# Attention on one core: the products with v for two units at a time

**Trace summary.** One profiled execution on the slowest core, in us unless ns is written; L12 is line 12 of the kernel. 1 busy time (PEld: TensorE's weight loads), 2 busy tenths in 40 slices (PEclk: granted clock), 3 DMA queues, 4 the chain that ended last, 5 costly groups with the idle time before them and its releaser, 6 DMA issues. The chain is left out here.

```text
span 1182.8 us, 21523 instructions
## 1 busy us (share of the span) xinstructions
PE 1071.7 (91%) x6008; PEld 459.5 (39%) x6008; DVE 878.4 (74%) x1853; ACT 756.3 (64%) x1471; POOL 262.4 (22%) x225
## 2 busy tenths in 40 slices
PE   4899999999999999999999999999996997679970
PEld 1123333333333333343333334333322565567650
DVE  4878788887888787888888788888842569983116
ACT  2057778776877778687877878777775653124324
POOL 3101102020202012020202102020000013768655
PEclk9999999998999999999999999999998899889995
DMA  4704251433324151523424251432000830023246
GB/s 134 224 20 136 74 149 56 128 104 78 120 60 137 43 163 57 139 84 96 122 59 135 78 145 51 129 101 71 11 2 0 249 116 1 1 65 90 26 86 216
DMA packets 91672, 110.96 MB, mean 94 GB/s; under 512 B 10321, under 2 KB 80209, under 8 KB 86993
## 3 DMA queue, kind: packets, MB, share of 16 engines
q1 hardware_dynamic: 86608, 103.36, 30.7%
q0 software_dynamic: 4992, 6.82, 3.0%
HBM read 57.53 MB, written 51.84 MB: 92 GB/s over the span
## 5 line engine op out<-in xcount | busy, mean ns | idle before, releaser
L565 DVE TENSOR_REDUCE neg_max<-max_ps 128x1 f32<-128x512 f32 x1024 | 656.5, 682 | 157.8 <-PE max_ps L349 157.6
L444 ACT ACTIVATE probs<-exp_ps 128x512 f32<-128x512 f32 x1024 | 542.7, 604 | 204.4 <-PE exp_ps L364 193.4
L349 PE MATMUL max_ps<-k_stack,q_stack 72*128 72x512 bf16 x1024 | 362.7, 394 | 5.9 <-DMA k_stack<-qk_rows 5.1
L364 PE MATMUL exp_ps<-q_stack,k_stack 75*128 75x512 bf16 x1024 | 352.2, 386 | 10.2 <-ACT probs L444 10.2
L375 PE MATMUL pv_ps<-probs,v_ones 128*32 128x512 f32 x2048 | 275.5, 610 | 4.6 <-ACT out_raw L497 2.9
L364 PEld LDWEIGHTS exp_ps<-q_stack,k_stack 75*128 75x128 bf16 x1024 | 99.2, 98 | 372.7 <-ACT probs L444 287.3
L243 POOL TENSOR_TENSOR rest<-whole,part 128x512 f32<-128x512 f32 x32 | 36.9, 1153 | 580.0 <-ACT whole L459 580.0
L349 PEld LDWEIGHTS max_ps<-k_stack,q_stack 72*128 72x128 bf16 x1024 | 99.7, 97 | 96.1 <-DVE neg_max L565 30.9
L1135 ACT ACTIVATE hidden<-h_ps,fb_sb 128x512 f32<-128x512 f32 x64 | 43.7, 688 | 45.5 <-PE h_ps L981 45.5
L375 PEld LDWEIGHTS pv_ps<-probs,v_ones 128*32 128x32 f32 x2048 | 40.6, 108 | 79.1 <-ACT probs L444 32.6
L981 PE MATMUL h_ps<-x1T,fw_sb 128*128 128x512 f32 x128 | 66.6, 650 | 0.7 <-ACT x1T L1116 0.7
(11 more groups left out here) (163 smaller groups left out, 844.8 us busy)
## 6 DMA issues: line engine op xcount, KB each, us to landing
qk_rows<-part SPq DMA_DIRECT2D x96, 384.0 KB, 3.9
q_stack<-qk_rows SPq DMA_DIRECT2D x32, 576.0 KB
k_stack<-qk_rows SPq DMA_DIRECT2D x32, 576.0 KB
x_stage<-in_L_attn_x POOLq DMA_DIRECT2D x16, 256.0 KB, 4.3
z<-in_L_attn_x SPq DMA_DIRECT2D x16, 256.0 KB, 8.3
x_rows<-z SPq DMA_DIRECT2D x16, 256.0 KB, 2.4
sum_rows<-z SPq DMA_DIRECT2D x16, 256.0 KB, 2.8
z<-sum_rows SPq DMA_DIRECT2D x16, 256.0 KB, 5.9
```

The costliest lines, as they stand in the source:

```text
L349: nc.tensor.matmul(max_ps[:, n % BANKS, :], q_stack[c][0:QK_ROWS, h, t * P:(t + 1) * P], k_stack[c][0:QK_ROWS, h, :], start=True, stop=Tru ...
L364: nc.tensor.matmul(exp_ps[:, n % BANKS, :], k_stack[c][0:ROWS, h, t * P:(t + 1) * P], q_stack[c][0:ROWS, h, :], start=True, stop=True).the ...
L444: nc.scalar.activation(probs[u % 2][:, j, :], exp_ps[:, n % BANKS, :], ACT.Exp, scale=SCALE).then_inc(exp_done, 1)
L565: nc.vector.tensor_reduce(neg_max[h // HALF][:, h % HALF, t:t + 1], max_ps[:, (ST * h + t) % BANKS, :], AX.X, ALU.max, negate=True).then_i ...
```

**Starting point.**

- median of 3 runs: 1180.23 us (1176.9 to 1180.76)
- profiled execution, its own time: 1184.51 us
- profiled execution, span: 1182.8 us
- mean granted TensorE clock: 0.965
- TensorE busy: 1071.7 us, 91%
- VectorE busy: 878.4 us, 74%
- ScalarE busy: 756.3 us, 64%
- GpSimd busy: 262.4 us, 22%
- idle of TensorE before the scores for the exponentials: 10.2 us
- idle of TensorE before the scores for the maxima: 5.9 us

**Reference program.**

```python
# x: (16, 512, 128) float32, 16 heads of 8
qkv = jnp.einsum('bse,ef->bsf', x, w_qkv)
q, k, v = ...                                  # (b, h, s, d) each
scores = jnp.einsum('bhsd,bhtd->bhst', q, k) * scale
attn = jax.nn.softmax(scores, axis=-1)
out = jnp.einsum('bhst,bhtd->bhsd', attn, v)
out = out.transpose(0, 2, 1, 3).reshape(b, s, e)
x = _layernorm(x + jnp.einsum('bse,ef->bsf', out, w_out), axis=-1)
x = _layernorm(x + ffn(x), axis=-1)            # 8 experts, top 2
```

**Change tried.** The products with v are issued at even units only, for the two units before. The probabilities are kept in four buffers, and ScalarE's wait for a free one moves accordingly.

```diff
+BURST = 2
...
-    probs = [sb(f"probs{i}", [P, GROUP, S], F32) for i in range(2)]
+    probs = [sb(f"probs{i}", [P, GROUP, S], F32) for i in range(2 * BURST)]
...
                 mm = nc.tensor.matmul(pv_ps[VW * j:VW * (j + 1), :], v_ones[v_slot][:, t, g * GROUP + j, :],
-                                      probs[u % 2][:, j, :], start=(t == 0), stop=(t == ST - 1))
+                                      probs[u % (2 * BURST)][:, j, :], start=(t == 0), stop=(t == ST - 1))
...
-                if u > 0:
-                    pv(b, c, u - 1)
-                elif known is None or known > 0:
-                    pv(b - 1, 1 - c, UNITS - 1)
+                if u % BURST == 0:
+                    for back in range(BURST, 0, -1):
+                        if u > 0:
+                            pv(b, c, u - back)
+                        elif known is None or known > 0:
+                            pv(b - 1, 1 - c, UNITS - back)
...
-        pv(BATCH - 1, 1, UNITS - 1)
+        for back in range(BURST, 0, -1):
+            pv(BATCH - 1, 1, UNITS - back)
...
-            if 0 in heads and (not isinstance(b, int) or 16 * b + u >= 2):
-                act.wait_ge(pv_done, 16 * b + u - 1)
+            if 0 in heads and (not isinstance(b, int) or 16 * b + u >= 2 * BURST):
+                act.wait_ge(pv_done, 16 * b + u - 2 * BURST + 1)
...
-                nc.scalar.activation(probs[u % 2][:, j, :], exp_ps[:, n % BANKS, :], ACT.Exp,
+                nc.scalar.activation(probs[u % (2 * BURST)][:, j, :], exp_ps[:, n % BANKS, :], ACT.Exp,
                                      scale=SCALE).then_inc(exp_done, 1)
```

**Outcome.** Slower: a run takes 5.3% more time than it did.

| | before | after |
|---|---|---|
| median | 1180.49 us (4 runs, 1176.9 to 1180.77) | 1241.82 us (4 runs, 1238.66 to 1246.57) |
| ratio to before, 95% interval | | 1.053 [1.0483, 1.0578] |
| span of the profiled execution | 1182.8 us | 1243.2 us |
| mean granted TensorE clock | 0.965 | 0.960 |
| attention, first score for the exponentials to last product with v | 843.3 us | 904.8 us |

The change costs 61 us, all of it in the attention stage. The lengths of stages are taken from the starts of TensorE's matrix products in the two traces.

What follows compares the result with a forecast made beforehand. The prediction took TensorE, 9 tenths busy, to bound the attention stage, with slack on VectorE and ScalarE. From 1180 us it took off 15 saved and added 25 of waits for banks: 1190 us, range 1169 to 1208.

Steps and rivals of the forecast that it cites:

- Saved by pairs: Attention, products with v: about 0.1 us of entry into and exit from the narrow form saved per pair, 128 times, 13 us.
- The wait on out_raw: Attention stage: this wait of 2.9 us should go as well, making the saving about 15 us together.
- The two pairs of units with nothing between them: Scores of units 13 to 14 and 15 to 0: TensorE waits for banks, losing about 0.7 and 0.5 us.
- Pairs of units with a side product between them: Bank wanted 1 us later; only pairs with two ScalarE copies or an awaited VectorE normalisation lose 0.1 to 0.3 us each.
- 25 of 32 us: Bank waits in attention: 2 us a batch over 16 batches, +32 us, of which 25 taken as likely because stalls overlap.
- The rival in the prediction: Attention: only two bare pairs lose (+14 us), 0.125 us saved per pair (-16), 4.6 us idle gone: 1173 us; chance of faster 0.26.

**Why the prediction was right in its direction and wrong in its size.**

The prediction was 1190 us, 10 us slower, range 1169 to 1208. Measured were 1241.8 us, 61 us slower. The main cause is the one that it named, waits of TensorE for banks that their readers have not yet emptied, but these waits cost 5.0 us more a batch where 2.0 were forecast, and a second cost was not in the sum.

The main cause outright: the changed kernel issues two blocks of scores with at most a short side product between them. TensorE writes a block of eight tiles in 1.75 us; ScalarE needs about 2.0 us for its four tiles and VectorE 2.5, and each has three banks. With a pair of products with v only behind every second block, the readers have arrears at the second block, and TensorE waits 5.4 us a batch against 0.4 before. That is 16 x 5.0 = 80 us. With both readers reading half the columns, in an otherwise unchanged kernel with pairs, these waits fall to 0.8 us a batch and the kernel takes 1160.1 us; its partner with single products takes 1166.6. With full reads the pairs stand at 1241.8 against 1178.1 for single products with the same four buffers. The same order of work is 64 us slower with the slow readers and 6.5 us faster with the quick ones.

Point by point:

- *Saved by pairs: 0.1 us of entry and exit, 13 us.* Too small. A pair takes 1.86 us where two single ones take 2.00, and the entry into the narrow products, which hides in the end of the operation ahead of them, costs another 0.09 us. Together 0.235 us, 30 us in all. The wait on out_raw went as forecast: from 4.6 us to 0.1 of idle time.
- *The two pairs of units with nothing between them, 13 to 14 and 15 to 0, lose 0.7 and 0.5 us, since the eighth tile of a kind can't be written before the fifth is read.* Near in size: 0.83 and 0.81. But from 15 to 0 that is partly luck, for 0.80 of the 0.81 us stand before the first tile of the new batch and not before its fourth: it goes into the bank of the tile just before it. By the prediction's own times that tile is read at 0.43 + 3 x 0.49 + 0.60 = 2.50 us and its bank wanted at 1.75, which makes 0.75.
- *Pairs of units with a side product between them lose 0.1 to 0.3 us each, 0.8 a batch.* This is the step that failed. It took every side product for about 1 us. That is near the projections' length (0.86 us to the next operation); but the four transposes hold TensorE for 0.43 us only, and four of the six side products between an odd and an even unit are such transposes. With 0.43 in it the prediction's way of reckoning comes near: in unit 1 ScalarE has two extra copies, its fifth tile is read at 0.43 + 7 x 0.49 + 0.1 = about 4.0 us after the block's start, TensorE wants the bank at 1.75 + 0.43 + 1.1 = 3.28, and the difference of 0.7 is what was measured (0.75). With the projection of 0.86 us in between, the measured wait is 0.35. Behind unit 3 a second thing is missing from the prediction, the early reuse of a bank: the first maximum of the next batch goes into the bank of the one just before it, which VectorE has read at 0.77 + 3 x 0.60 + 0.68 = 3.25 us, while TensorE wants the bank at 1.75 + 0.43 + 0.22 = 2.40; that makes 0.85, and 0.99 was measured. The six cost 3.65 us a batch in place of 0.8.
- *25 of 32 us, since stalls overlap.* There was no such relief: each wait stands in a unit of its own, and the odd block behind a pair of products starts with the readers idle (0.1 us of waits in all odd units of a batch).
- *Nothing was reckoned for the loop's edges and the clock.* Where one turn of two batches ends and the next begins, ScalarE pauses, for 2.36 us in one edge of the changed kernel and 2.8 us at the longest. It did so before too, for 2.55 and 2.7 us at two edges. In the changed kernel there are no products with v behind unit 15, and TensorE waits 0.6 us for a bank just ahead of the pause. At all five inner edges two of its starts then lie 1.4 to 2.5 us apart, and its granted clock is 0.5 for 3.4 or 6.8 us, in all 23.9 us; before, this came at two of the five edges, for 10.2 us. In the whole attention stage 34.1 us run at that level, against 10.2 before. At that level a pair of products takes 3.6 us in place of 1.86, so about half of the difference, 12 us, is lost by this estimate. With the batches written out and no loop no edge runs at half clock, 10.2 us of the last batch do, and the difference between pairs and single products falls from 64 to 49 us.

The ledger: 30 us saved, 80 us of waits inside the batches (with the 3 us of the wait on out_raw already taken off), 12 us of clock, which is 62 us more; the attention stage grew by 61.5 (843.3 to 904.8 us). Against the kernel with four buffers and single products, which has no half clock in this stage, the edges cost 15 us more; by the same estimate some 12 of them are clock (half of 23.9 us) and 3 the longer waits. No run changed the clock alone.

Is it the readers' arrears alone, or also the uneven ring, in which 64 tiles turn through three banks? A run put the last tile of each batch in another bank, so that the next tile no longer waits for the one just before it. Two waits of 0.80 and 0.98 us vanished, four smaller ones came up around them, the sum stayed at 5.4 us a batch, and the time at 1244.3 us. That shows that moving the early reuse gains nothing; it does not show that the reuse costs nothing, as two tiles then reuse a bank after two tiles in place of three. With an even ring, by the same way of reckoning, ScalarE would have the fifth tile read at 3.5 us behind unit 3 (wanted at 3.28), and VectorE at 3.85 behind unit 15 (wanted at 3.25): 0.2 and 0.6 us in place of 0.99 and 0.81. So some 1 us a batch, or 16 us in all, may hang on it. This is an estimate, and no run shows it.

The rival in the prediction, 1173 us with the stalls hidden behind side products, had the size of the saving per pair too low, 0.125 us for 0.235, and put two waits of 0.5 us a batch at 14 us, where 16 batches make 16. Its condition, that only the two bare pairs of units lose, did not hold. With quick readers it nearly did, and the kernel then was 6.5 us faster than its partner: less than the saving, since the loop's edges still cost.

**What to carry to other kernels.**

A narrow product between two blocks of wide ones is also the time in which the readers of PSUM catch up. Before such fillers are bunched, compare for the bunched order, block by block, when the reader empties the bank with when TensorE wants it again; a reader with time to spare on average can still be late (VectorE was 74% busy and ScalarE 64% before the change). Take the length of what stays in between from the start of the next operation, kind by kind, and look at loop edges by themselves, since a pause there costs more when the filler next to it is gone. Where the tiles of a turn don't divide by the number of banks, reckon the early reuse by itself.

**What the runs showed of the hardware that was not expected.**

- Products with v on 32 columns cost 0.09 us at the entry and 0.14 us more inside two single groups than in one pair: 0.235 us for each avoided change of form.
- Four transposes of 128 x 128 hold TensorE for 0.43 us, from start to next start, while the profile page before draws one of them 272 ns long: the drawn length of a matrix product is not its price.
- In the changed kernel two starts of TensorE lay 1.4 to 2.5 us apart at each inner edge of the loop, and the granted clock was 0.50 for 3.4 or 6.8 us there, though TensorE was busy again. Such a distance alone did not always bring this: 1.97 us in the kernel before, 1.77 us with four buffers and single products, and 2.07 us with quick readers and pairs passed at a granted clock of 1.00. Waits of 0.3 to 1.0 us, eight a batch, were seldom followed by it: in the kernel with pairs and no loop, which has them all, it came in the last batch only, for 10.2 us.
- A loop of two batches a turn left a pause of 2.36 to 2.8 us on ScalarE at three of its five inner edges, which the profile puts down to no wait; what makes it is open. With the batches written out, TensorE's long wait there is gone but each batch is 0.5 to 0.8 us longer, and the kernel with single products gained nothing (1180.1 us).
